# A causal attention and fp8 layer on one Trainium2 core: the later query half goes first in the matmul stream, and three projections become float32r products of high and low parts

## The chip, the core and the metric

One NeuronCore of one Trainium2 chip runs the whole program. The metric is the time of one launch on the device in microseconds (us). The kernel before took 2901.68 us (median of 3 runs, 2892.88 to 2904.8).

## The reference, cut to what matters

The input is a batch of 16 sequences of 1024 rows and 256 columns, float32. Per sequence:

```python
qkv = x @ (sigma_qkv / sigma(W_qkv) * W_qkv)          # 256 -> 768
q, k, v = split into 16 heads of 16
att = softmax(where(causal, q @ k.T * 16 ** -0.5, -max))
o = (att @ v) @ (sigma_proj / sigma(W_proj) * W_proj) # 256 -> 256
x1 = layernorm(x + o)
xq = fp8_e4m3(clip(x1 / input_scale, -448, 448)) * input_scale
result = layernorm(x1 + xq @ (weight * weight_scale).T + bias)
```

The rounding to fp8 in the middle asks that everything ahead of it is close to float32: a bfloat16 projection is not enough.

## The kernel before, in words

A first block (`weights_block`) loads the weights, works out the two spectral norms and leaves scaled weights in SBUF. The second (`layers_block`) is one long program without loops, written out from a plan. Its engines run in order, each its own list, and meet at semaphores.

**Attention** works on groups of 4 heads, 4 groups per sequence, 64 in all. A group has two query halves of 512 (`c` = 0 and 1) and 12 steps (`STEPS`, L243): half 0 with 4 key tiles of 128, then half 1 with 8. A step makes scores of 4 heads (L850, up to 512 columns each, three PSUM banks in turn), their exponentials on ScalarE (L976), a causal cut of the diagonal block on GpSimd (L1166), and two steps later (`LAG`) the product with V into one PSUM bank (L869). After the last step of a half, ScalarE evacuates that bank (L983), TensorE transposes it (an `out` job, L898), VectorE divides by the sums and SyncE stores it to a scratch in DRAM (L780).

The exponent needs each row's maximum first, from a first product of Q and K (L882), 38 jobs (`MAXIMA`) per group, reduced on VectorE (L1059 with the causal mask, L1064 without). They are done for the group ahead while a group's steps run, in the order of the query tiles 0 to 7. GpSimd splits the maxima of one half into three bfloat16 parts (`split`, L1183 to L1190); a `shift` job transposes them (L891), VectorE copies them to `a_shift_t` (L1079), and SyncE writes them with four DMAs (one per head) as three more rows of the Q stack (L773), so that the score product subtracts the maximum by itself. The scores of half `c` wait for these DMAs (`shift_loaded[c]`). Q and K are held as stacks of 96 rows of bfloat16 parts, loaded from scratch with 12 DMAs of 128 KB per group (`load_stacks`, L600) and one of V (L606); there are four such pairs of stacks, and the load for group u + 2 stands in SyncE's list at the beginning of group u.

**Projection** of the sequence two ahead (`project_items`) and **output projection, norms, fp8 and second product** of the sequence behind (`finish_items`) go beside attention, 50 slots over the 4 groups of one sequence. Per half of a sequence (32 halves): the input is transposed (`p_xt`, L906), copied (L986), and multiplied with the Q and K weights in 8 jobs of 256 columns (`p_qk`, L915, two float32 matmuls each), whose results are split into three bfloat16 parts: `p_hi` (ScalarE, L993), `p_left` (VectorE, L1097), `p_mid` (ScalarE, L997), `p_lo` (GpSimd, L1194). Then V in 4 jobs (`p_v`, L920). The finish has `f_ot` (L927, copy L1008), four `f_pj` (L935, float32 with the projection's weights), the norm, the rounding to fp8 with VectorE and GpSimd (L1126 to L1216), `f_qt` (L943), and four `f_ff` (L951 and L954, seven bfloat16 matmuls each).

**The order of the work** is made by `group_events` (attention jobs in proportion to planned costs, with `shift` and `out` at fixed places in the list of `attention_jobs`) and `weave` (slots by a due time in planned cost). All transposes, projections and second products use bank 0 (`X_BANK`); maxima, shifts and outs use banks 1 to 3.

SyncE issues every DMA, on one queue, in the order of the plan.

Of the kernel before, what the change touches and what calls it, by code (L numbers as in the profile page):

```python
# [18 lines left out]
FP32 = mybir.dt.float32  # L19
BF16 = mybir.dt.bfloat16  # L20
# [50 lines left out]
def weights_block(nc, mem, W, A):  # L71

    with ExitStack() as ctx:
# [19 lines left out]
        coef = m.sb("coef", [P, 2])  # L93
        ffn_t = m.sb("ffn_t", [P, KC, D])
# [19 lines left out]
        with nc.Block() as block:  # L114
# [68 lines left out]
            def _(dve):  # L183
# [48 lines left out]
                for c in range(KC):  # L232

                    for part in range(2):
                        nc.vector.tensor_scalar(
                            W["qk"][:, c, :, part * GD:(part + 1) * GD],
                            qkv_raw[:, c, part * D:(part + 1) * D].rearrange("p (g d) -> p g d", g=NG),
                            coef[:, 0:1], None, ALU.mult)
                    nc.vector.tensor_scalar(W["v"][:, c, :], qkv_raw[:, c, 2 * D:3 * D], coef[:, 0:1], None, ALU.mult)
                    nc.vector.tensor_scalar(W["proj"][:, c, :], proj_raw[:, c, :], coef[:, 1:2], None, ALU.mult)  # L240

STEPS = [(c, kt) for c in range(2) for kt in range(HT * (c + 1))]  # L243
# [4 lines left out]
PROBS = 4  # L248
LAG = 2
# [6 lines left out]
COLS = 256  # L256
BETWEEN = 0.95
# [21 lines left out]
def maxima_jobs():  # L279

    out = []
    for qt in range(NT):
# [9 lines left out]
MAXIMA_HALF = sum(qt < HT for qt, *_ in MAXIMA)  # L292
# [3 lines left out]
class Job:  # L296

    number: int
# [9 lines left out]
class Event:  # L309
# [10 lines left out]
    first: bool = False  # L320
    bank: int = 0
# [16 lines left out]
def group_events(u, first=False, last=False):  # L338
# [14 lines left out]
    def lay_jobs():  # L353
        nonlocal jobs_spent
        while todo and jobs_spent * steps_cost <= steps_spent * jobs_cost:
            e = todo[0]
            if e.kind == "out" and len(out) < evacuated_at.get((e.u, e.x), 10 ** 6) + 4 and steps_spent <= steps_cost:
                break
            todo.pop(0)
# [36 lines left out]
def first_maxima():  # L396

    out = [Event("begin", -1), Event("spread", -1)]
    left = {0: MAXIMA_HALF, 1: len(MAXIMA) - MAXIMA_HALF}
    for i, (qt, _, heads, _, n) in enumerate(MAXIMA):  # L400
        e = Event("max", 0, i, 0, heads * (n + 100) / 960, M_BANK, first=i == 0)
# [5 lines left out]
        if i == MAXIMA_HALF + 4:  # L407
            out.append(Event("shift", 0, 0, 0, 0.3, M_BANK))
    return out

def project_items(ahead, h, fills):

    slots = []
# [3 lines left out]
    xt_last = pe  # L419
    slots[1].append(Event("p_load_next", ahead, 0, h, needs=pe))  # L420
    for i in range(NG * 2):
# [866 lines left out]
```

## Time and profile before

| | |
|---|---|
| median of 3 runs | 2901.68 us |
| the profiled execution | 2898.49 us, span 2896.8 us |
| mean granted clock of TensorE | 0.94 of full speed |
| busy share: TensorE, weight loads, VectorE, ScalarE, GpSimd | 88%, 44%, 71%, 65%, 32% |
| matmuls | 17044 |
| DMA | 275 MB, mean 95 GB/s |

TensorE's share is of the whole span, with a start and an end in which it is much less. Whether it is the bound has to be read from a stretch of the steady part, group by group.

### The profile page before, as it was taken

How to read it: one execution, taken by the hardware profiler on the slowest of the kernel's cores; microseconds unless marked ns; L12 is line 12 of the kernel's file. 1: busy time of each engine (PE TensorE's matmuls, PEld its weight loads, DVE VectorE, ACT ScalarE, POOL GpSimd, SP SyncE). 2: the span in 40 equal slices, each digit the busy share in tenths (PEclk: the TensorE clock that was granted, in tenths of full speed). 3: DMA queues.
4: the chain of work that ended last, by engine and by line, in shares of the span. 5: the costliest groups of instructions: out<-in, count | busy, mean ns of one | idle time of the engine just before them, and what ended most of it. 6: DMA issues, size and time to landing. Idle time of an engine off the chain costs nothing.

```text
span 2896.8 us, 52023 instructions
## 1 busy us (share of the span) xinstructions
PE 2545.6 (88%) x17044; PEld 1263.4 (44%) x17044; DVE 2067.5 (71%) x6827; ACT 1897.0 (65%) x4357; POOL 915.3 (32%) x1747
## 2 busy tenths in 40 slices
PE   4369989898998989899898989989898998988885
PEld 3234444444444444444444444444444444433333
DVE  2257678686877868687686868868686876868662
ACT  3147667675776767577676767767676776766563
POOL 1112233233333323333332333333232333323132
PEclk7689999999999999999999999999999999999887
DMA  2564465545545564454556445454654545454301
GB/s 69 95 119 79 89 115 89 117 90 109 94 100 109 88 119 91 106 94 103 105 89 122 90 104 95 106 106 85 123 92 102 99 103 105 84 102 66 76 17 54
DMA packets 266286, 275.26 MB, mean 95 GB/s; under 512 B 87329, under 2 KB 204194, under 8 KB 266018
## 3 DMA queue, kind: packets, MB, share of 16 engines
q1 hardware_dynamic: 266018, 271.93, 48.6%
q8 instruction: 138, 2.26, 0.4%
q14 instruction: 130, 1.06, 0.1%
HBM read 169.61 MB, written 100.66 MB: 93 GB/s over the span
## 4 chain that ended last, share of the span: by engine, by line
PE 62%; DVE 14%; DMA 7%; ACT 6%; POOL 4%; SPq 3%; issue 3%; DVEq 0%; ACTq 0%; POOLq 0%
PE a_s L850 15%; PE a_pv L869 15%; PE a_bank L882 13%; DVE a_masked L1059 6%; DMA a_q<-a_shift_t 6%; PE a_bank L915 5%; PE a_bank L920 4%; PE a_bank L935 3%; PE a_bank L954 3%; ACT a_probs L976 2%; SPq L600 2%; DVE p_left L1097 1%; DVE a_row_part L1064 1%; POOL f_xq L1216 1%; DVE f_magic L1134 1%
## 5 line engine op out<-in xcount | busy, mean ns | idle before, releaser
L976 ACT ACTIVATE a_probs<-a_s 128x512 f32<-128x512 f32 (+3 forms) x3072 | 1407.5, 491 | 649.7 <-PE a_s L850 634.9
L1059 DVE CUSTOM_DVE_ANT_0 a_masked<-a_bank,w_causal 128x128 f32<-128x128 f32 (+3 forms) x2048 | 912.8, 484 | 382.7 <-PE a_bank L882 375.5
L850 PE MATMUL a_s<-a_q,a_k 99*128 99x512 bf16 (+3 forms) x3072 | 1016.6, 337 | 164.9 <-DMA a_q<-a_shift_t 152.6
L882 PE MATMUL a_bank<-a_k,a_q 96*128 96x512 bf16 (+3 forms) x3072 | 846.2, 335 | 33.2 <-DMA a_q<-scratch_qk 22.0
L1064 DVE TENSOR_REDUCE a_row_part<-a_bank 128x1 f32<-128x512 f32 x1024 | 662.8, 683 | 143.1 <-PE a_bank L882 140.5
L869 PE MATMUL a_pv<-a_probs,a_v 128*32 128x512 f32 (+3 forms) x6144 | 665.3, 505 | 29.1 <-POOL a_probs L1166 18.6
L850 PEld LDWEIGHTS a_s<-a_q,a_k 99*128 99x128 bf16 x3072 | 294.2, 98 | 785.8 <-ACT a_probs L976 420.3
L1166 POOL TENSOR_SCALAR_AFFINE_SELECT a_probs<-a_probs 128x512 f32<-128x512 f32 x512 | 331.7, 648 | 853.5 <-ACT a_probs L976 853.2
L882 PEld LDWEIGHTS a_bank<-a_k,a_q 96*128 96x128 bf16 x3072 | 290.2, 100 | 260.8 <-issue 39.4
L1194 POOL TENSOR_TENSOR p_parts<-p_left,p_parts 128x256 bf16<-128x256 f32 x256 | 183.0, 715 | 570.3 <-ACT p_parts L997 570.3
L915 PE MATMUL a_bank<-p_xt,w_qk 128*128 128x256 f32 x1024 | 272.5, 391 | 25.1 <-DVE p_left L1097 13.6
L869 PEld LDWEIGHTS a_pv<-a_probs,a_v 128*32 128x32 f32 x6144 | 122.8, 109 | 277.3 <-issue 181.8
L915 PEld LDWEIGHTS a_bank<-p_xt,w_qk 128*128 128x128 f32 x1024 | 188.2, 195 | 72.9 <-DVE p_left L1097 22.2
L1097 DVE TENSOR_TENSOR p_left<-a_bank,p_parts 128x256 f32<-128x256 f32 x256 | 107.4, 419 | 110.9 <-ACT p_parts L993 110.8
L997 ACT ACTIVATE p_parts<-p_left 128x256 bf16<-128x256 f32 x256 | 106.8, 417 | 94.9 <-DVE p_left L1097 92.0
L993 ACT ACTIVATE p_parts<-a_bank 128x256 bf16<-128x256 f32 x256 | 99.0, 387 | 74.0 <-PE a_bank L915 63.6
L935 PE MATMUL a_bank<-w_proj,f_ot 128*128 128x256 f32 x512 | 141.9, 404 | 6.0 <-ACT f_ot L1008 6.0
L920 PE MATMUL a_bank<-w_v,p_xt 128*128 128x256 f32 x512 | 133.0, 383 | 0.9 <-DVE p_left L1097 0.7
L935 PEld LDWEIGHTS a_bank<-w_proj,f_ot 128*128 128x128 f32 x512 | 98.9, 205 | 28.1 <-issue 9.5
L954 PE MATMUL a_bank<-w_ffn,f_xqt 128*128 128x256 bf16 x768 | 110.8, 283 | 0.0
L1116 DVE BATCH_NORM_STATS2 f_stats<-f_y 128x6 f32<-128x256 f32 x256 | 106.3, 417 | 0.0
L1183 POOL CAST a_shift<-a_row_max 128x16 bf16<-128x16 f32 x128 | 27.3, 213 | 239.2 <-DVE a_row_max L1059 200.7
(101 smaller groups left out, 2044.8 us busy)
## 6 DMA issues: line engine op xcount, KB each, us to landing
scratch_qk<-p_parts SPq DMA_DIRECT2D x96, 512.0 KB, 4.1
a_k<-scratch_qk SPq DMA_DIRECT2D x384, 128.0 KB, 6.8
a_q<-scratch_qk SPq DMA_DIRECT2D x384, 128.0 KB, 7.2
p_x<-L_attn_batch SPq DMA_DIRECT2D x32, 512.0 KB, 7.7
scratch_v<-p_v SPq DMA_DIRECT2D x32, 512.0 KB, 3.5
a_vin<-scratch_v SPq DMA_DIRECT2D x64, 256.0 KB, 9.8
scratch_out<-a_out_n SPq DMA_DIRECT2D x128, 128.0 KB, 2.3
f_x<-L_attn_batch SPq DMA_DIRECT2D x32, 512.0 KB, 4.2
```

The source lines that it names most:

```text
L850: nc.tensor.matmul(s_ps[(HG * s + h) % S_BANKS][:, 0:cols], k_stack[buf][0:STACK, h, kt * P:(kt + 1) * P], q_stack[buf][0:STACK, h, first: ...
L869: last = nc.tensor.matmul(pv_ps[32 * h:32 * h + 32, at:at + cols], v_ones[u % 2][:, kt, h, :], probs[s % PROBS][:, h, 0:cols], start=kt == ...
L882: last = nc.tensor.matmul(into[:, i * n:(i + 1) * n], q_stack[buf][0:ROWS, h0 + i, qt * P:(qt + 1) * P], k_stack[buf][0:ROWS, h0 + i, k0:k ...
L915: last = nc.tensor.matmul(into[:, 0:COLS], W["qk"][:, c, g, :], p_x_t[:, c, cols], start=c == 0, stop=c == KC - 1)
L920: last = nc.tensor.matmul(into[:, 0:D], p_x_t[:, c, x * P:(x + 1) * P], W["v"][:, c, :], start=c == 0, stop=c == KC - 1)
L935: last = nc.tensor.matmul(into[:, 0:D], f_o_t[:, c, x * P:(x + 1) * P], W["proj"][:, c, :], start=c == 0, stop=c == KC - 1)
L954: last = nc.tensor.matmul(into[:, 0:D], x_qt[:, c, x * P:(x + 1) * P], W["ffn"][:, part, c, :], start=False, stop=(c, part) == (KC - 1, 2))
L976: nc.scalar.activation(probs[s % PROBS][:, h, 0:cols], s_ps[(HG * s + h) % S_BANKS][:, 0:cols], ACT.Exp, scale=SCALE).then_inc(exp_done, 1)
L1059: last = nc.vector.tensor_tensor_reduce(out=masked[job.bank][:, i * cols:(i + 1) * cols], in0=from_bank[:, i * cols:(i + 1) * cols], in1=W ...
L1064: last = nc.vector.tensor_reduce(to, from_bank[:, 0:heads * cols].rearrange("p (h k) -> p h k", h=heads), AX.X, ALU.max)
L1166: nc.gpsimd.affine_select(out=block_, in_=block_, compare_op=ALU.is_ge, fill=0.0, base=0, pattern=[[0, HG], [1, P]], channel_multiplier=-1 ...
L1194: nc.gpsimd.tensor_tensor(part[:, 2], p_left[x % 2][:], part[:, 1], ALU.subtract).then_inc(p_lo_ready, 1)
```

## The change

1. `STEPS` and `MAXIMA` take query half 1 first, half 0 after it. The counts that semaphores are compared with follow (`2 * group + 1 - x` for `2 * group + x`). The finish works on half 1 first as well.
2. The `shift` of half 1 of the group ahead stands six maxima jobs into the early half, near the end of the group before; that of half 0 fourteen jobs into the group itself. The `out` jobs are moved likewise.
3. Three Q and K stacks in place of four. The load for group u + 2 waits until the last scores of group u - 1, and not the first.
4. `p_qk`, `p_v` and `f_pj` multiply float32r operands. Weights and input are split into a high part (a copy rounded to float32r) and a low part (the rest), and a product is high x high + high x low + low x high. `p_qk` is now 4 pairs of jobs of 512 columns, three matmuls each; `p_v` and `f_pj` six matmuls of 256 columns. New are `p_xt_hi`, `f_ot_hi` (ScalarE) and `p_xt_lo`, `f_ot_lo` (GpSimd), two of each per half of a sequence.
5. `p_hi`, `p_left`, `p_mid` and `p_lo` take 512 columns at a time, 4 of each per half.
6. One `full` semaphore per bank; `a_masked` in bfloat16; `f_scaled` is gone and its work is done in `f_y1`, so that the first `f_add1` waits for the fp8 rounding of the half before.
7. The planned cost `BETWEEN` goes from 0.95 to 0.7, that of a float32 job from 0.95 to 0.65.

```diff
-STEPS = [(c, kt) for c in range(2) for kt in range(HT * (c + 1))]
+STEPS = [(c, kt) for c in (1, 0) for kt in range(HT * (c + 1))]
+STACKS = 3
-BETWEEN = 0.95
+PRODUCTS = ((0, 0), (0, 1), (1, 0))
+BETWEEN = 0.7
...
-    for qt in range(NT):
+    for qt in list(range(HT, NT)) + list(range(HT)):
...
-    out[0].first = True
-    out.insert(22, Event("out", 0, 0, 0, 0.9, M_BANK))
-    out.insert(MAXIMA_HALF + 9, Event("shift", 1, 0, 0, 0.3, M_BANK))
-    out.insert(10, Event("out", -1, 1, 0, 0.9, M_BANK))
-    out.insert(7, Event("shift", 0, 1, 0, 0.3, M_BANK))
+    out[0].first = out[MAXIMA_LATE].first = True
+    out.insert(MAXIMA_LATE + 6, Event("shift", 1, 1, 0, 0.3, M_BANK))
+    out.insert(MAXIMA_LATE + 3, Event("out", 0, 1, 0, 0.9, M_BANK))
+    out.insert(14, Event("shift", 0, 0, 0, 0.3, M_BANK))
+    out.insert(8, Event("out", -1, 0, 0, 0.9, M_BANK))
...
-        pe = Event("p_xt", ahead, c, h, 0.55, fills)
-        slots.append([pe, Event("p_xt_copy", ahead, c, h, needs=pe)])
+        pe = array_event("p_xt", ahead, c, h, 0.55, fills)
+        slots.append([pe, ev("p_xt_copy", c, pe), ev("p_xt_hi", c, pe), ev("p_xt_lo", c)])
...
-    for i in range(NG * 2):
-        pe = Event("p_qk", ahead, i, h, 0.95, fills, needs=xt_last)
-        slots.append([pe, Event("p_hi", ahead, i, h, needs=pe), Event("p_left", ahead, i, h, needs=pe),
-                      Event("p_mid", ahead, i, h, needs=pe), Event("p_lo", ahead, i, h)])
+    for g in range(NG):
+        pe = array_event("p_qk", ahead, g, h, 0.65, fills)
+        slots.append([pe])
+        slots.append([array_event("p_qk_more", ahead, g, h, 0.65, needs=pe), ev("p_hi", g, pe), ev("p_left", g, pe),
+                      ev("p_mid", g, pe), ev("p_lo", g)])
...
-                                sp.wait_ge(scores_ready, EXPS * (NG * it + u - 1) + 1)
+                                sp.wait_ge(scores_ready, EXPS * (NG * it + u))
...
-                    if e.kind == "p_qk":
+                    if e.kind in ("p_qk", "p_qk_more"):
+                        c = int(e.kind == "p_qk_more")
+                        into = bank[(made or job).bank]
                         if x == 0:
-
-                            pe.wait_ge(free[made.bank], made.after)
-                        g, cols = x // 2, slice(x % 2 * COLS, x % 2 * COLS + COLS)
-                        for c in range(KC):
-                            last = nc.tensor.matmul(into[:, 0:COLS], W["qk"][:, c, g, :], p_x_t[:, c, cols],
-                                                    start=c == 0, stop=c == KC - 1)
-                        last.then_inc(full, 1)
+                            pe.wait_ge(p_xt_lo_ready, KC * half_number(e, it) + c + 1)
+                        for w_part, x_part in PRODUCTS:
+                            last = nc.tensor.matmul(into[:], W["qk"][:, w_part, c, x, :], p_x_parts[:, x_part, c, :],
+                                                    start=(c, w_part, x_part) == (0, 0, 0),
+                                                    stop=(c, w_part, x_part) == (1, 1, 0))
+                        if c == 1:
+                            last.then_inc(full[made.bank], 1)
...
                     if e.kind == "f_pj":
                         if x == 0:
-
-                            pe.wait_ge(free[made.bank], made.after)
+                            pe.wait_ge(f_ot_lo_ready, KC * (half_number(e, it) + 1))
                         for c in range(KC):
-                            last = nc.tensor.matmul(into[:, 0:D], f_o_t[:, c, x * P:(x + 1) * P], W["proj"][:, c, :],
-                                                    start=c == 0, stop=c == KC - 1)
+                            for w_part, o_part in PRODUCTS:
+                                last = nc.tensor.matmul(into[:, 0:D], f_o_parts[:, o_part, c, x * P:(x + 1) * P],
+                                                        W["proj"][:, w_part, c, :],
+                                                        start=(c, w_part, o_part) == (0, 0, 0),
+                                                        stop=(c, w_part, o_part) == (1, 1, 0))
...
+                    if e.kind == "f_ot_hi":
+                        act.wait_ge(free[made.bank], made.after)
+                        nc.scalar.activation(f_o_parts[:, 0, x, :], f_o_t[:, x, :], ACT.Copy).then_inc(f_ot_hi_ready, 1)
...
+                    if e.kind == "f_ot_lo":
+                        pool.wait_ge(f_ot_hi_ready, KC * n + x + 1)
+                        nc.gpsimd.tensor_tensor(f_o_parts[:, 1, x, :], f_o_t[:, x, :],
+                                                f_o_parts[:, 0, x, :].bitcast(FP32), ALU.subtract
+                                                ).then_inc(f_ot_lo_ready, 1)
```

`p_v` changes as `f_pj` does, and `p_xt_hi` and `p_xt_lo` are written as `f_ot_hi` and `f_ot_lo`.

## Rows read from the trace of the kernel before

**Rows 1.** The page: busy us (share of the span) and instructions by engine.

```profile
PE 2545.6 (88%) x17044; PEld 1263.4 (44%) x17044; DVE 2067.5 (71%) x6827; ACT 1897.0 (65%) x4357; POOL 915.3 (32%) x1747
```

**Rows 2.** Busy time by stretch: five groups of heads in a row, from 1422.40 us on.

```profile
core 0: us, PE busy (x) PEld busy (x) DVE busy (x) ACT busy (x) POOL busy (x), PEclk, DMA share, GB/s
1422.40:1461.70 39.30, 37.48 (x274) 18.48 (x273) 34.01 (x107) 27.30 (x65) 16.29 (x26) 1.00 0.54 98
1461.70:1501.50 39.80, 39.25 (x262) 19.62 (x261) 33.16 (x112) 31.67 (x75) 14.09 (x31) 1.00 0.50 83
1501.50:1540.90 39.40, 38.14 (x273) 19.30 (x272) 30.59 (x103) 28.86 (x68) 15.57 (x29) 1.00 0.26 80
1540.90:1590.60 49.70, 39.99 (x261) 19.82 (x260) 30.73 (x103) 29.56 (x67) 11.09 (x25) 0.90 0.75 133
```

**Rows 3.** Waits of TensorE: who waited for whom, us, times, longest.

```profile
PE a_s L850 <- DMA a_q<-a_shift_t: 152.6, 19, 9.9
PE a_bank L915 <- DVE p_left L1097: 13.6, 21, 4.5
```

**Rows 4.** SyncE's issues around the long group's stall, in order of time.

```profile
1541.31 0.36 SPq L801 DMA_DIRECT2D scratch_v<-p_v  x1
...
1548.16 0.42 SPq L606 DMA_DIRECT2D a_vin<-scratch_v  x1
...
1549.66 2.76 SPq L773 DMA_DIRECT2D a_q<-a_shift_t  x4
```

**Rows 5.** The chain that ended last, at that stall.

```profile
1551.78 9.80 DMA a_q<-a_shift_t
```

**Rows 6.** Busy time by stretch, in the stall and behind it; columns as in rows 2.

```profile
1552.00:1562.00 10.00, 0.37 (x1) 0.13 (x2) 0.71 (x2) 0.00 (x0) 0.12 (x1) 0.69 0.95 193
1562.00:1566.00 4.00, 4.00 (x16) 1.22 (x15) 1.77 (x4) 1.79 (x3) 1.42 (x5) 0.50 0.02 4
```

**Rows 7.** TensorE in order of time: start, us, and what.

```profile
1523.08 1.03 PE L915 MATMUL a_bank<-p_xt,w_qk 128*128 128x256 f32 x4
1523.95 0.38 PE L850 MATMUL a_s<-a_q,a_k 99*128 99x512 bf16 x1
...
1616.72 0.82 PE L954 MATMUL a_bank<-w_ffn,f_xqt 128*128 128x256 bf16 x6
1617.37 0.38 PE L850 MATMUL a_s<-a_q,a_k 99*128 99x512 bf16 x1
...
1445.73 0.60 PE L898 MATMUL a_bank<-w_ident,a_out_t 128*128 128x128 f32 x4
1446.16 0.38 PE L850 MATMUL a_s<-a_q,a_k 99*128 99x512 bf16 x1
```

**Rows 8.** Groups of instructions, shapes apart: busy us, mean ns of one, idle before.

```profile
L915 PEld LDWEIGHTS a_bank<-p_xt,w_qk 128*128 128x128 f32 x1024 | 188.2, 195 | 72.9 <-DVE p_left L1097 22.2 <-ACT p_xt L986 14.4 <-issue 1.3
L1212 POOL TENSOR_TENSOR f_scaled<-f_scaled,f_magic 128x512 f32<-128x512 f32 x64 | 81.9, 1280 | 25.8 <-DVE f_magic L1134 25.8
L986 ACT ACTIVATE p_xt<-a_bank 128x512 f32<-128x512 f32 x64 | 38.0, 597 | 40.1 <-PE a_bank L906 39.9
```

**Rows 9.** All engines in order of time: the first output projection of a sequence.

```profile
1546.39 0.65 ACT L1008 ACTIVATE f_ot<-a_bank 128x512 f32<-128x512 f32 x1
1548.19 1.03 PE L935 MATMUL a_bank<-w_proj,f_ot 128*128 128x256 f32 x4
```

**Rows 10.** TensorE in order of time: last steps of a group, first of the next.

```profile
1534.87 0.28 PE L850 MATMUL a_s<-a_q,a_k 99*128 99x256 bf16 x1
...
1540.92 0.38 PE L850 MATMUL a_s<-a_q,a_k 99*128 99x512 bf16 x1
```

**Rows 11.** A shift in order of time; from the DMA issues, a small one's landing.

```profile
1522.31 0.39 PE L891 MATMUL a_bank<-w_ident_b,a_shift 128*12 128x128 bf16 x4
...
1523.18 2.74 SPq L773 DMA_DIRECT2D a_q<-a_shift_t  x4
...
w_bias<-bias_parts SPq DMA_DIRECT2D x3, 0.5 KB, 1.7
```

More of the change, by code:

```diff
@@ L320 @@
     first: bool = False
+    array: bool = False
     bank: int = 0
@@ L688, in layers_block @@
         evacuated = m.sem("a_evacuated")
-        full = m.sem("a_full")
+        full = [m.sem(f"a_full{i}") for i in range(BANKS)]
         free = [m.sem(f"a_free{i}") for i in range(BANKS)]
@@ L809, in handle @@
                     if e.kind == "f_load_o" and h == 0:
-                        sp.wait_ge(full, made.number + 1)
+                        sp.wait_ge(full[made.bank], made.after)
                         load_output(b, 1)
@@ L885, in handle @@
                                                     start=i == 0, stop=i == heads - 1)
-                        last.then_inc(full, 1)
+                        last.then_inc(full[job.bank], 1)
                     if e.kind == "shift":
-                        pe.wait_ge(split_step, 4 * (2 * group + x + 1))
+                        pe.wait_ge(split_step, 4 * (2 * group + 1 - x + 1))
                         for t in range(HT):
@@ L893, in handle @@
                                                        W["ident_b"][:])
-                        last.then_inc(full, 1)
+                        last.then_inc(full[job.bank], 1)
                     if e.kind == "out":
-                        pe.wait_ge(evacuated, 2 * group + x + 1)
+                        pe.wait_ge(evacuated, 2 * group + 1 - x + 1)
                         for t in range(HT):
@@ L899, in handle @@
                                                        W["ident"][:])
-                        last.then_inc(full, 1)
+                        last.then_inc(full[job.bank], 1)
                     if e.kind == "p_xt":
@@ L945, in handle @@
                                     x_q[:, t, c * P:(c + 1) * P], W["ident_b"][:])
-                        last.then_inc(full, 1)
+                        last.then_inc(full[job.bank], 1)
                     if e.kind == "f_ff":
@@ L956, in handle @@
                                                         stop=(c, part) == (KC - 1, 2))
-                        last.then_inc(full, 1)
+                        last.then_inc(full[job.bank], 1)
                 run(handle)
@@ L1050, in handle @@
                         from_bank = bank[job.bank]
-                        if e.first and not start_of_all:
-                            dve.wait_ge(split_step, 4 * (2 * group - 1))
-                        dve.wait_ge(full, job.number + 1)
+                        if e.first and qt < HT and not start_of_all:
+                            dve.wait_ge(split_step, 4 * 2 * group)
+                        dve.wait_ge(full[job.bank], job.after)
                         heads_of = slice(h0, h0 + heads)
@@ L1074, in handle @@
                     if e.kind == "shift":
-                        dve.wait_ge(full, job.number + 1)
+                        dve.wait_ge(full[job.bank], job.after)
                         if not start_of_all:
@@ L1081, in handle @@
                     if e.kind == "out":
-                        dve.wait_ge(full, job.number + 1)
+                        dve.wait_ge(full[job.bank], job.after)
                         view = bank[job.bank][:].rearrange("p (t h d) -> p t h d", t=HT, h=HG)
@@ L1109, in handle @@
                             dve.wait_ge(stored, 16 * n + 16)
-                        dve.wait_ge(full, made.number + 1)
+                        dve.wait_ge(full[made.bank], made.after)
                         nc.vector.tensor_tensor(y2[:, x, :], bank[made.bank][:, 0:D], x1[h][:, x, :], ALU.add
```

212 lines of the change are left out of this document (116 added, 96 removed).

## The prediction

> **What bounds the kernel now.** I read the page first, then the waits of TensorE, then busy time group by group, and last the order in time around the one large wait.
>
> The page has TensorE busy for 88% of the span, VectorE 71%, ScalarE 65%, GpSimd 32% [rows 1]. That is an average with a slow start and end in it. Cut into groups, three of four take 39.3, 39.8 and 39.4 us and hold 37.5 to 39.3 us of busy TensorE: in them TensorE is the bound, and what is taken off it comes off the time. VectorE is next, 34.0 us busy of 39.3 in one of them. The fourth group takes 49.7 us, has no more work than its neighbours (39.99 us, part of it at half clock) and a mean granted clock of 0.90 [rows 2].
>
> The list of waits says what is in that group: the scores wait for the DMA that writes the shift rows, 152.6 us in 19 waits, longest 9.9 [rows 3]. Nothing else that TensorE waits for is a tenth of it, apart from the input loads of the start. The chain shows one such wait, 9.80 us from the last issue on [rows 5]. SyncE issued the four shift DMAs at 1549.66, right behind V's store at 1541.31 (512 KB), the 13 loads of a group (1.8 MB, the last at 1548.16) and two further loads of 512 KB [rows 4]. The DMA engines are 0.95 busy throughout the stall [rows 6]: these small writes queue behind some 3 MB. After it TensorE works for about 4.4 us at the granted clock 0.50, that is at 1.2 GHz, having been idle for 10 us [rows 6].
>
> **What the change takes away.**
> (a) The stall. Half 1 now comes first, and its shift rows are written near the end of the group before, when the group's loads have long landed. Half 0's rows are sent about 0.36 of a group in, behind the loads, but their scores come only after the eight steps of half 1. Four short steps are left at the end, 12 us, so with a group of 38 us they are needed at about 26 us. In the long group the loads were through 20.7 us after its start (1540.9 to 1561.6) [rows 2, 5]. Five us of room: that wait goes, 152.6 us. It goes with its half clock: 4.4 us at half rate cost at most 2.2 us per stall; the long groups without their wait are only about 0.8 us longer than their neighbours (49.7 less 9.8 against 39.4 gives 0.5) [rows 2, 5]. I take 1.5 for 15 stalls, 23 us. With three stacks the load for group u + 2 starts at group u's begin in every group, not earlier as in three of four now. It is needed one group (38 us) later and took 20.7 us at its worst, so it costs nothing unless that cover is gone.
>
> (b) Float32 products. A job of two float32 matmuls of 256 columns is four records and holds TensorE for 0.87 us (1523.08 to 1523.95), 0.43 us per matmul. Six bfloat16 matmuls of 256 columns, each with weights of its own, hold it for 0.65 us (1616.72 to 1617.37), 0.108 each [rows 7]. No row shows a float32r matmul. The lower bound is bfloat16's 0.108 us per 256 columns; the upper is float32's 0.43. Below 0.108 is excluded, as that row streams back to back. I take 0.11, as float32r is one record of one pass and the row nearest to that is bfloat16's. Per half sequence, 16 + 8 + 8 matmuls at 0.43 are 13.9 us (8 jobs of `p_qk`, 4 of `p_v`, 4 of `f_pj`, at 0.87). After it, 24 matmuls of 512 columns at 0.215 and 48 of 256 at 0.11 are 10.4. The difference is 3.4 us, times 32 halves 109 us, all on the bounding engine.
>
> **What it adds.**
> (c) The first `f_pj` of a sequence now waits for copy, high and low part. Now it starts at 1548.19, 1.15 us after the copy ends at 1547.04 [rows 9]. Then ScalarE needs another 0.6 us, after an exponential or not, and GpSimd 1.28 us [rows 8]: it would start at about 1549.5, 1.3 us late, 16 times, 21 us. (Bounds: 0 and 3 us each.) The other half's transposes stand five slots ahead of their use, and `p_qk` needs the low parts two slots later: hidden by three other slots' work.
> (d) Half 1's shift must land within what is left of the group. By the planned costs, its transposes come after the first score of step 10. In the trace a group has 6.05 us from that score to the next group's first (1534.87 to 1540.92) [rows 10]; less 0.4 for cheaper jobs and 0.3 for what lies ahead, 5.3 are left. From the transposes to the first issue are 0.87 us, to the fourth 3 x 0.69 more, and a small DMA lands in 1.7: 4.6 us, up to 5.1 behind a VectorE instruction [rows 11]. It just fits. I count 0.2 us for each of 64 groups, 13 us (bounds 0 and 2 us each).
> (e) Bank 0 is held over two slots by a `p_qk` pair, and its copies are twice as long; TensorE already loses 13.6 us to this [rows 3]. GpSimd has eight instructions of 1.28 us per half in place of eight of half the width [rows 8], which may delay a causal cut, and VectorE has little room in some groups. 20 us (0 to 90).
> (f) More weight preparation, and an unhidden high and low part at the end: 10 us (0 to 20).
> ScalarE gains four copies of 0.6 us per half and loses four starts; `a_masked` in bfloat16 changes no instruction's columns; the per-bank semaphores release the same instructions: nothing, hidden under TensorE.
>
> **Sum.** The profiled execution took 2898.5 us (span 2896.8), 3 less than the median of the runs. 2898.5 - 152.6 - 23 - 109 + 21 + 13 + 20 + 10 = 2678; I forecast 2680.
>
> **The rivals.**
> *Slower: a float32r product costs more than a bfloat16 one.* Its place is the 96 units of 256 columns per half (24 x 2 + 48). At 0.215 each, as a float32 record streams (0.87 over four) [rows 7], they take 20.6 us in place of 10.4: 326 us more, 3006. It decides from the price p per unit at which 2680 + 32 x 96 x (p - 0.11) reaches 2898: 0.18 us. For it: float32 operands stream at two columns' time per column in each record. Against: three products at that rate would be 1.5 times float32's own time. Chance 0.07.
> *Slower: the weight loads are not hidden.* There are 72 loads per half in place of 64, each behind a product half as long. A float32 load and 128 columns repeat in 0.11 us (four in 1445.73 to 1446.16), so a load costs at most that. If each stood alone, 72 x 0.11 is 7.9 us per half, 253 us: 2930. Against it: loads of 195 ns on record run under passes 0.215 apart with no gap [rows 7, 8]. Chance 0.04. The Trainium skill, "TensorE: Matmul & The Clock Gate", section "Measured speedup vs the span model", lets a weight load overlap a matmul in flight only where the row groups differ; by that rule every load of a full array would stand alone and this rival would be the outcome, and the rows of `p_qk` speak against it.
> *The gain of (b) is absorbed.* VectorE is 34.0 of 39.3 us busy in one group of four, and bank 0 is served in chains of ScalarE and VectorE. If groups stay at 39.4, 2680 + 100 = 2780. Chance 0.14.
> *Half 1's shift is late in every group*, by 2 us, because of a VectorE backlog, an issue ahead of it, or a shorter end of the group: 64 x 1.8 = 115 us, 2795. For it: a margin of 0.2 to 0.7 us against a path of five steps. Chance 0.14.
> *The stall only moves* to half 0's shift or to the input's transposes, because the loads start later in three groups of four: 10 us per sequence, 2680 + 165 = 2845. Chance 0.03.
> *Two of the last three together*, about 2900, no change: 0.03. (About 0.5% is what a measurement of this kernel can tell from no change.)
>
> **How the numbers follow.** The forecast, 2680, has 0.55. Faster by over 0.5%: 0.55 + 0.14 + 0.14 + 0.03 = 0.86. Within 0.5%: 0.03. Slower: 0.07 + 0.04 = 0.11. The range goes down to 2610, where (c) to (f) cost nothing and the half clock 2.2 us per stall, and up to 2840, which takes in the absorbed gain, the late shift, and (c) and (e) at their upper ends.
>
> **What would show it.** Right: no wait of some 10 us for `a_q<-a_shift_t`, a granted clock near 1.0 in the steady part, groups of about 37.8 us, one record of about 0.11 us pitch per 256 columns of `p_v` and `f_pj`, a wait of about 1.3 us at the first `f_pj` (on GpSimd). Wrong: a pitch of 0.2 us or more in those records; groups still near 39.4 with VectorE above 90%; a wait for `a_q<-a_shift_t` in each of 64 groups, at its beginning; or a long wait at half 0's first scores.

## The result, and the profile after

The change took the time from 2900.4 us (median of 4 runs beside it, 2892.9 to 2904.8) to 2721.3 us (2719.7 to 2722.8): a ratio of 0.9385, 95% interval 0.9364 to 0.9406, 6.2% faster. The forecast was 2680, so 179 us came off where 218 were expected from the profiled execution. The range (2610 to 2840) holds the result.

The page of the kernel after, busy us by engine:

```profile
span 2718.0 us, 52061 instructions
PE 2444.6 (90%) x17300; PEld 1193.7 (44%) x17300; DVE 2056.3 (76%) x6705; ACT 1928.1 (71%) x4228; POOL 1040.7 (38%) x1747
```

Against [rows 1] TensorE lost 101 us of busy time, but the span lost 179. GpSimd grew by 125 us: its eight instructions per half are now 512 columns wide.

Busy time by stretch, kernel after: five groups of heads in a row, columns as in [rows 2] (which announces five groups and shows four, those of one sequence):

```profile
1285.30:1325.60 40.30, 37.28 (x264) 18.15 (x263) 30.34 (x100) 30.59 (x67) 15.23 (x27) 1.00 0.63 128
1325.60:1364.70 39.10, 37.02 (x275) 17.68 (x274) 33.96 (x107) 28.59 (x63) 18.10 (x26) 1.00 0.52 96
1364.70:1404.00 39.30, 38.04 (x269) 18.79 (x268) 32.85 (x110) 32.42 (x74) 15.93 (x30) 1.00 0.48 82
1404.00:1442.90 38.90, 36.92 (x278) 18.40 (x277) 30.41 (x103) 28.05 (x64) 15.44 (x27) 1.00 0.61 127
1442.90:1485.10 42.20, 38.90 (x264) 18.51 (x263) 30.37 (x102) 30.62 (x67) 15.23 (x27) 0.96 0.59 123
```

The group of 49.7 us is gone. Four groups are now 40.3 + 39.1 + 39.3 + 38.9 = 157.6 us, against 168.2 in [rows 2]. But the other three did not fall from some 39.4 to 37.8, as forecast. TensorE's busy time did fall, and it stands idle for more of each group. Before, four groups held 154.9 us busy, so 13.3 idle, of which 9.8 were the stall and 3.5 all the rest. Now they hold 149.3 busy and 8.3 idle. **The rest of the idle time went from 3.5 to 8.3 us per sequence.** The last row is the first group of the next sequence: it has the same work as the first row, takes 1.9 us longer and has a granted clock of 0.96.

The waits of TensorE after: total us, times, longest. Left out are those of the start and the end and most under 7.

```profile
PE a_bank L961 <- POOL f_oparts L1233: 27.3, 17, 7.2
PE a_bank L919 <- ACT a_out_t L1011: 27.0, 30, 1.5
PE a_pv L890 <- POOL a_probs L1197: 24.7, 16, 3.3
...
PE a_bank L919 <- DVE a_row_part L1095: 18.5, 15, 1.4
PE a_s L871 <- ACT a_probs L1004: 15.2, 28, 1.3
PE a_bank L912 <- DVE a_row_max L1090: 12.6, 30, 0.7
...
PE a_s L871 <- DMA a_q<-a_shift_t: 1.3, 1, 1.3
```

The wait of [rows 3], 152.6 us for the shift rows, is 1.3 us, once, in the first group. In its place there is no large wait but some nine small ones per sequence, 0.4 to 1.5 us long, which with a few shorter ones make the 8.3 us. Three of these rows belong to attention's own transposes, the `out` jobs (L919) and the `shift` jobs (L912): 27.0 + 18.5 + 12.6 = 58.1 us. In the kernel before, the one such row of over 4 us was

```profile
PE a_bank L891 <- DVE a_row_max L1059: 4.1, 14, 0.4
```

**Half 1's shift.** All engines in order of time, kernel after, at the end of a group (the next begins with the score at 1364.66):

```profile
1358.60 0.39 PE L912 MATMUL a_bank<-w_ident_b,a_shift 128*12 128x128 bf16 x4
...
1359.93 2.69 SPq L794 DMA_DIRECT2D a_q<-a_shift_t  x4
```

From the transposes to the next group's first score are 6.1 us (forecast 5.3). The first issue comes 1.3 us behind them and the fourth ends at 1362.62. The last of the four small writes has landed at 1363.7, by the time at which the trace shows its semaphore reached: 5.1 us, the upper end of the forecast path. That leaves 1.0 us. At the four group ends of this sequence the margins are 1.2, 3.5, 1.0 and 1.0 us. The path isn't the same at each: it takes 4.8 to 6.6 us, and the longest, 6.6, meets a lead of 7.6. Half 0's shift landed 6.1 us before its scores in the fifth group (1463.6 against 1469.7), where 5 were forecast.

**The first output projection.** All engines in order of time, kernel after, in the first group of a sequence:

```profile
1292.20 0.66 ACT L1037 ACTIVATE f_ot<-a_bank 128x512 f32<-128x512 f32 x1
...
1292.90 0.63 ACT L1041 ACTIVATE f_oparts<-f_ot 128x512 fp32r<-128x512 f32 x1
...
1293.61 1.27 POOL L1233 TENSOR_TENSOR f_oparts<-f_ot,f_oparts 128x512 fp32r<-128x512 f32 x1 [2.32 <-ACT f_oparts L1041]
...
1295.02 0.93 PE L961 MATMUL a_bank<-w_proj,f_oparts 128*128 128x256 f32 x6 [1.15 <-POOL f_oparts L1233]
```

It is the chain that was forecast, copy, high part, low part, and TensorE idles 1.15 us for its last link.

**A float32r job.** TensorE in order of time, kernel after:

```profile
1428.38 0.27 PE L871 MATMUL a_s<-a_q,a_k 99*128 99x256 bf16 x1
1428.41 0.94 PE L936 MATMUL a_bank<-p_xparts,w_qk 128*128 128x512 f32 x3
1429.18 0.23 PE L871 MATMUL a_s<-a_q,a_k 99*128 99x128 bf16 x1
```

Records of TensorE overlap, so a job is measured from start to start of its neighbours, less the columns of the matmul before it: 1429.18 - 1428.38 - 0.11 = 0.69 us. The median over the trace is 0.71, the same for three matmuls of 512 columns and for six of 256, which are the same 1536 columns: 0.119 us per 256 columns, where 0.11 was taken.

### The profile page after: what moved, and what is told of

It is laid out like the page before. It is cut to its first block, busy times and chain, and to the rows that moved or that the text cites. A ratio compares the mean times of both kernels' runs of the same rounds, so it can differ in the third digit from the quotient of the medians.

```text
span 2718.0 us, 52061 instructions
## 1 busy us (share of the span) xinstructions
PE 2444.6 (90%) x17300; PEld 1193.7 (44%) x17300; DVE 2056.3 (76%) x6705; ACT 1928.1 (71%) x4228; POOL 1040.7 (38%) x1747
## 4 chain that ended last, share of the span: by engine, by line
PE 68%; ACT 12%; DVE 7%; POOL 5%; issue 4%; DMA 2%; SPq 1%; ACTq 0%; POOLq 0%; DVEq 0%
PE a_pv L890 18%; PE a_s L871 17%; PE a_bank L903 14%; PE a_bank L936 5%; ACT a_probs L1004 4%; PE a_bank L961 3%; PE a_bank L944 3%; PE a_bank L982 3%; DVE p_left L1128 2%; PE a_bank L919 2%; ACT p_parts L1024 2%; DVE a_masked L1090 2%; POOL f_xq L1256 1%; PE a_bank L912 1%; ACT f_y L1049 1%
## 5 line engine op out<-in xcount | busy, mean ns | idle before, releaser
L1090 DVE CUSTOM_DVE_ANT_0 a_masked<-a_bank,w_causal 128x128 bf16<-128x128 f32 (+3 forms) x2048 | 909.8, 485 | 208.9 <-PE a_bank L903 202.7
L871 PE MATMUL a_s<-a_q,a_k 99*128 99x512 bf16 (+3 forms) x3072 | 994.0, 333 | 22.3 <-ACT a_probs L1004 15.2
L890 PE MATMUL a_pv<-a_probs,a_v 128*32 128x512 f32 (+3 forms) x6144 | 659.7, 501 | 31.6 <-POOL a_probs L1197 24.7
L936 PE MATMUL a_bank<-p_xparts,w_qk 128*128 128x512 f32 x768 | 255.2, 445 | 15.0 <-POOL p_xparts L1228 11.1
L1224 POOL TENSOR_TENSOR p_parts<-p_left,p_parts 128x512 bf16<-128x512 f32 x128 | 148.2, 1158 | 245.2 <-ACT p_parts L1027 245.2
L936 PEld LDWEIGHTS a_bank<-p_xparts,w_qk 128*128 128x128 f32 x768 | 137.2, 194 | 49.7 <-POOL p_xparts L1228 9.7
L961 PE MATMUL a_bank<-w_proj,f_oparts 128*128 128x256 f32 x768 | 130.4, 309 | 27.3 <-POOL f_oparts L1233 27.3
L1128 DVE TENSOR_TENSOR p_left<-a_bank,p_parts 128x512 f32<-128x512 f32 x128 | 88.5, 691 | 83.0 <-ACT p_parts L1024 80.3
L944 PE MATMUL a_bank<-w_v,p_xparts 128*128 128x256 f32 x768 | 127.8, 304 | 4.0 <-DVE p_left L1128 4.0
L961 PEld LDWEIGHTS a_bank<-w_proj,f_oparts 128*128 128x128 f32 x768 | 107.6, 198 | 46.5 <-issue 31.9
L1228 POOL TENSOR_TENSOR p_xparts<-p_xt,p_xparts 128x512 fp32r<-128x512 f32 x64 | 81.7, 1279 | 106.2 <-ACT p_xparts L1018 106.2
L919 PE MATMUL a_bank<-w_ident,a_out_t 128*128 128x128 f32 x512 | 80.7, 280 | 45.6 <-ACT a_out_t L1011 27.0
L944 PEld LDWEIGHTS a_bank<-w_v,p_xparts 128*128 128x128 f32 x768 | 104.4, 193 | 17.2 <-DVE p_left L1128 5.7
```

The lines of the kernel that those rows point to most:

```text
L871: nc.tensor.matmul(s_ps[(HG * s + h) % S_BANKS][:, 0:cols], k_stack[buf][0:STACK, h, kt * P:(kt + 1) * P], q_stack[buf][0:STACK, h, first: ...
L890: last = nc.tensor.matmul(pv_ps[32 * h:32 * h + 32, at:at + cols], v_ones[u % 2][:, kt, h, :], probs[s % PROBS][:, h, 0:cols], start=kt == ...
L936: last = nc.tensor.matmul(into[:], W["qk"][:, w_part, c, x, :], p_x_parts[:, x_part, c, :], start=(c, w_part, x_part) == (0, 0, 0), stop=( ...
L944: last = nc.tensor.matmul(into[:, 0:D], p_x_parts[:, x_part, c, x * P:(x + 1) * P], W["v"][:, w_part, c, :], start=(c, w_part, x_part) == ...
L961: last = nc.tensor.matmul(into[:, 0:D], f_o_parts[:, o_part, c, x * P:(x + 1) * P], W["proj"][:, w_part, c, :], start=(c, w_part, o_part) ...
L1090: last = nc.vector.tensor_tensor_reduce(out=masked[job.bank][:, i * cols:(i + 1) * cols], in0=from_bank[:, i * cols:(i + 1) * cols], in1=W ...
```

## The experiments

Twelve kernels. Each ratio is to the kernel before on the same chip, whose median was 2897 to 2899 us each time; with it stands the 95% interval. Half-clock time is the time at the lower clock level, 1.2 GHz, start and end of the program included. It is worked out from the mean granted clock, 2 x (1 - clock) x span: 348 us before (0.940), 185 us after (0.966).

**1. Everything but the products.** The new order and three stacks, but float32 products and no high and low parts. The rest of the change, as the 512-column parts and the planned costs, is kept:

```
-for w_part, x_part in PRODUCTS:
-    last = nc.tensor.matmul(..., W["v"][:, w_part, c, :], ...)
+last = nc.tensor.matmul(into[:, 0:D], p_x_t[:, c, x * P:(x + 1) * P],
+                        W["v"][:, c, :], start=c == 0, stop=c == 1)
```

> The new order, three stacks, half-1-first and all waits as in the changed kernel, but projection and output projection are float32 products again (one matmul of 512 or 256 columns where there were three), and the high and low parts of the input are gone. Theory (the float32r products save TensorE time and the engine is the bound): at a pitch of 0.117 us per 256 columns the products save 13.9 - 11.2 = 2.7 us per half, 86 us in all, of which some 20 us go back to waits for the low parts; so this kernel is slower than the changed one by 50 to 85 us, 2770 to 2805. It keeps no long wait for the shift DMAs. Rival (the products' gain is absorbed by other engines): 2715 to 2740.

2743.5 us, 0.947 [0.944, 0.950], between the two ranges that were expected. All but the products gives 155 us, and the products on top of it only 22. Groups of this kernel, each of the four places of a sequence once (its third, fourth, first, second):

```profile
1220.00:1260.40 40.40, 39.29 (x252) 17.74 (x250) 32.65 (x110) 31.54 (x72) 13.52 (x28) 1.00 0.47 80
1260.40:1299.80 39.40, 37.98 (x268) 18.05 (x267) 30.49 (x101) 28.14 (x63) 15.32 (x27) 1.00 0.60 128
1461.20:1501.80 40.60, 38.36 (x252) 17.37 (x251) 30.47 (x103) 29.12 (x63) 10.50 (x23) 1.00 0.62 125
1501.80:1541.10 39.30, 37.47 (x267) 17.32 (x266) 33.65 (x105) 27.42 (x61) 15.50 (x24) 1.00 0.52 95
```

Together 159.7 us, 153.1 busy, 6.6 idle. So of the 4.8 us of new idle time some 3 are there without the products, and some 1.7 come with them. With them the busy time falls by 3.8 us, and the groups by only 2.1. Attention's transposes wait here as in the kernel after, 27.0 + 16.8 + 14.1 = 57.9 us, so these waits don't come from the products:

```profile
PE a_bank L914 <- ACT a_out_t L998: 27.0, 30, 1.5
...
PE a_bank L914 <- DVE a_row_part L1080: 16.8, 15, 1.2
...
PE a_bank L907 <- DVE a_row_max L1075: 14.1, 30, 0.8
```

**2 and 3. The old order with the later loads, then with the products too.** Run 2 is the kernel before with the loads' wait moved to where three stacks would put it:

```
-sp.wait_ge(scores_ready, EXPS * (NG * it + u - 1) + 1)
+sp.wait_ge(scores_ready, EXPS * (NG * it + u))
```

Run 3 has that, three stacks and the float32r products, in jobs of 256 columns, in the old order.

> The kernel before with one number changed: the load of group u + 2 waits for the last scores of group u - 1, as three stacks ask for, in the old order (half 0 first). Theory (the small shift DMAs queue behind the group's 1.8 MB, and only the new order keeps them apart): half 1's scores come 12.4 us into the group, the loads of the other three groups take some 14 to 18 us from its start, so a wait of 3 to 6 us appears in each of some 48 groups that have none now: 3040 to 3200 us. Rival (the long wait has to do with the stores of the sequence's end only): 2895 to 2915.

> The float32r products, three stacks and late loads of the changed kernel in the old order of steps, maxima and shifts, with the eight 256-column jobs of before for Q and K (six matmuls each). Theory: e2 less what the products save (60 to 85 us), that is, slower than the kernel before. Rival (the products carry most of the result): 2800 or less.

Run 2: 3055.5 us, 1.054 [1.051, 1.056]. Run 3: 3116.9 us, 1.075 [1.073, 1.078]. TensorE's waits in run 2, then in run 3:

```profile
PE a_s L850 <- DMA a_q<-a_shift_t: 263.5, 61, 9.8
```

```profile
PE a_s L866 <- DMA a_q<-a_shift_t: 248.4, 61, 9.3
PE a_bank L931 <- POOL p_xparts L1222: 69.5, 32, 9.9
```

In the old order later loads bring the shift wait in nearly every group, so three stacks rest on the new order. Run 3 missed its expectation on the other side: 61 us slower than run 2 where 60 to 85 less were expected. It has a new wait of its own, for the input's low parts (69.5 us), and a clock of 0.910 against 0.921, which is 561 us of half-clock time against 483. That these two took more than the products gave is a reading of the trace, and no run takes them apart. Run 3 doesn't price the products.

**4. What float32r itself costs.** The same parts and weights in bfloat16:

```
-"w_v", [P, 2, KC, D], FP32R)     -p_x_parts = ... FP32R)
+"w_v", [P, 2, KC, D], BF16)      +p_x_parts = ... BF16)
```

> The changed kernel with high and low parts and weights held in bfloat16 in place of float32r: the same count of matmuls and copies, so the products keep only some 16 bits. Theory A (a float32r matmul streams as a bfloat16 one but loses some 0.01 us to its longer weight load): pitch 0.108 in place of 0.117, 10 to 30 us faster than the changed kernel, 2690 to 2711. Rival B (no difference in kind): 2716 to 2726. Rival C (a float32r load is much dearer where jobs begin): 50 us faster or more, below 2670.

2705.5 us, 0.933 [0.931, 0.935]: 16 us less. TensorE in order of time in this kernel:

```profile
794.68 0.27 PE L871 MATMUL a_s<-a_q,a_k 99*128 99x256 bf16 x1
794.80 0.81 PE L936 MATMUL a_bank<-p_xparts,w_qk 128*128 128x512 bf16 x3
795.45 0.22 PE L871 MATMUL a_s<-a_q,a_k 99*128 99x128 bf16 x1
```

The job takes 0.65 us here (median 0.66) against 0.71: 0.055 us more for float32r in 1536 columns. Is that paid once, when the job starts, or in each matmul? Run 8 below has a third of the job, one float32r matmul of 512 columns:

```profile
1333.31 0.27 PE L871 MATMUL a_s<-a_q,a_k 99*128 99x256 bf16 x1
1333.34 0.48 PE L936 MATMUL a_bank<-p_xparts,w_qk 128*128 128x512 f32 x1
1333.66 0.23 PE L871 MATMUL a_s<-a_q,a_k 99*128 99x128 bf16 x1
```

It takes 1333.66 - 1333.31 - 0.11 = 0.24 us, a third of 0.71. A third of the bfloat16 job is 0.22, and with 0.055 paid once it would be 0.27. So most of the difference lies in each matmul, some 8% per column, and not in the start of a job. A float32r weight load takes 194 ns against 99 for bfloat16; whether that is the reason no run shows.

**5, 6 and 12. Moving one piece of the plan.** Run 5 lets the output transposes come later, run 6 puts an empty slot between the second `f_ot` and the first `f_pj`, and run 12 does both:

```
-    ... and len(out) < evacuated_at.get(..., 10 ** 6) + 4):
+    ... and len(out) < evacuated_at.get(..., 10 ** 6) + 9):
```

```
+front0.insert(2, [])
 slots = front0 + p0[:10] + front1[:2] + back0 + ...
```

> The changed kernel with one planning number: an `out` job stands at least 9 places behind its evacuation in the plan, not 4. Theory (the new order puts the transposes of the output right behind ScalarE's evacuation, which costs TensorE 27 us in 30 waits and, in some sequences, a stretch at half clock at the end of the first group): that wait goes, 2721 - 27 - 10 gives 2670 to 2700. Rival (the waits only move on to the next user of banks 1 to 3): 2712 to 2725.

> The changed kernel with one empty slot between the transposes `f_ot` of a sequence's first half and its first `f_pj`, so that the low part has one slot (some 3 us) more. Theory (the low part costs 1.15 us once per sequence): the wait on f_oparts goes from 27 us to 10 or less, 2700 to 2708. Rival (the wait stands where another would come anyway): 2715 to 2725.

> The changed kernel with e5's and e6's edits together. e6 alone gave 2702, e5 alone moved the waits on. Theory (the two act on different places): 2690 to 2702. Rival (the plan's order shifts and the waits return elsewhere, as in e5): 2700 to 2720.

Run 5: 2719.7 us, 0.938 [0.937, 0.940], no change. Waits of TensorE in run 5:

```profile
PE a_bank L903 <- DVE a_row_part L1095: 25.1, 23, 3.1
...
PE a_s L871 <- ACT a_probs L1004: 23.7, 43, 2.2
...
PE a_bank L903 <- POOL a_probs L1197: 11.5, 13, 0.9
```

The 27.0 and 18.5 us ahead of the `out` transposes are gone, and these stand in their place (6.7, 15.2 and 0.2 us before this edit, so 38 us more). Run 6: 2701.8 us, 0.932 [0.931, 0.933], 20 us less, at the time expected, but not for the reason expected. Waits of TensorE in run 6:

```profile
PE a_s L872 <- ACT a_probs L1005: 41.1, 67, 1.3
PE a_pv L891 <- POOL a_probs L1198: 33.9, 28, 3.3
PE a_bank L962 <- POOL f_oparts L1234: 27.3, 17, 7.2
...
PE a_bank L920 <- ACT a_out_t L1012: 1.7, 4, 0.8
```

The wait that the slot was to fill is unchanged, 27.3 us. The slot shifted the rest of the plan against the groups. With that the waits ahead of the `out` transposes fell from 45.5 to 2.5 us in all, those for the exponentials and the cuts rose by 35, and the time fell by 20: one expectation met with its mechanism wrong. A plan moved by one slot is thus worth as much as the 22 us of the products in run 1, so those 22 hold for this plan, and a difference of this size between two runs doesn't tell its cause by itself. Run 12: 2708.5 us, 0.934 [0.933, 0.936], no better than run 6. Run 6 is the fastest kernel here that leaves no work out.

**7. The price of missing the margin.** Half 1's shift four places later in the plan:

```
-out.insert(MAXIMA_LATE + 6, Event("shift", 1, 1, ...))
+out.insert(MAXIMA_LATE + 10, Event("shift", 1, 1, ...))
```

> The changed kernel with the shift of half 1 four maxima jobs later in the group before (10 in place of 6 into the early half). In the changed kernel its rows land 1.0 to 1.2 us before the next group's first scores in three groups of four, and 3.5 in the fourth; four maxima of 512 columns are 3.8 us by planned cost. Theory (that landing has little room): a wait of about 2.6 us at the start of three groups of four, 0.3 in the fourth, 130 us and some half clock: 2820 to 2900. Rival (room is larger than it looks): 2720 to 2750.

3021.8 us, 1.042 [1.041, 1.044]: 300 us slower than the kernel after, and well beyond what was expected. Wait of TensorE in run 7, then busy time by stretch behind one of these waits:

```profile
PE a_s L871 <- DMA a_q<-a_shift_t: 216.6, 64, 4.6
```

```profile
1299.50:1302.90 3.40, 3.40 (x15) 1.03 (x16) 1.60 (x3) 1.68 (x3) 0.00 (x0) 0.61 1.04 155
1302.90:1306.30 3.40, 3.40 (x24) 1.99 (x23) 2.67 (x11) 2.23 (x5) 0.00 (x0) 0.89 1.07 119
```

The wait came in each of the 64 groups, 3.4 us on average. This one was followed by a stretch at a granted clock of 0.61 and then 0.89, that is with part of it at 1.2 GHz, and every group has such a part. Half-clock time over the run rose from 185 to 477 us (clock 0.921). 300 / 64 = 4.7 us per group for a wait of 3.4.

**8 to 11. Who absorbs the gain.** Run 8 computes only the product of the high parts, and leaves out the two with a low part; the low parts are still made. Run 9 is the kernel after with GpSimd's low parts computed for 16 of 512 columns. Run 10 has both edits. Run 11 is run 8 with VectorE's unmasked maxima taken over half of the columns:

```
-PRODUCTS = ((0, 0), (0, 1), (1, 0))                  (8, 10, 11)
+PRODUCTS = ((0, 0),)
-tensor_tensor(p_x_parts[:, 1, x, :], ...)            (9, 10)
+tensor_tensor(p_x_parts[:, 1, x, 0:16], ...)
-... "p (h k) -> p h k", h=heads), AX.X, ALU.max)     (11)
+... "p (h k) -> p h k", h=heads)[:, :, 0:cols // 2], AX.X, ALU.max)
```

> The changed kernel with only the high x high product of the three: p_qk, p_v and f_pj lose two thirds of their matmuls, everything else stays (the low parts are made and waited for, and left out of the result). TensorE loses 2/3 of 11.4 us per half, 243 us. Theory A (TensorE alone is the bound): 2470 to 2510. Theory B (in the groups with the norms VectorE is 87% busy and waits fill in, so part of what TensorE saves is absorbed, as with the float32r products): 2550 to 2640. Theory C (nearly all is absorbed): over 2660.

> The changed kernel with GpSimd's three low parts (of the input, of the attention output, and of Q and K) made for 16 of 512 columns only; the rest of these parts stays zero and is left out of the result. All waits and all other work stay. GpSimd loses about 8 x 1.2 us per half, 300 us of its 1041. Theory A (the low parts' length on GpSimd is what absorbs: it holds up the first f_pj, 27 us, and the causal cuts, 25 us): 2660 to 2690. Theory B (VectorE and ScalarE absorb; GpSimd only shows in these two rows): 2695 to 2715.

> e8 (only high x high products) with the low parts made for 16 of 512 columns. e8 took 2601 us where TensorE alone as the bound gave 2470 to 2510. Theory A (GpSimd absorbs): 2500 to 2550. Theory B (it does not): 2575 to 2600.

> e8 (only high x high products) with the maxima without a mask taken over half of their columns (the other half of the keys is left out of these maxima); VectorE loses some 0.27 us in 1024 reductions, 275 us of about 2050. Theory B (VectorE absorbs what TensorE saves in e8): 2500 to 2550. Theory A (GpSimd) or ScalarE: 2580 to 2600.

Run 8: 2601.4 us, 0.898 [0.896, 0.899]. Two of three products are 243 us of TensorE (two thirds of 0.71 us in 512 jobs); taking them away gave 120. Half of what comes off TensorE is lost again. Waits of TensorE in run 8:

```profile
PE a_pv L890 <- POOL a_probs L1197: 51.2, 40, 3.3
PE a_s L871 <- ACT a_probs L1004: 46.5, 113, 1.3
```

Run 9: 2676.7 us, 0.924 [0.922, 0.925]. TensorE's work is whole, only GpSimd is relieved (1040.7 to 797.3 us busy), and 45 us come off. Waits of TensorE in run 9:

```profile
PE a_pv L891 <- POOL a_probs L1198: 9.1, 15, 3.3
...
PE a_bank L962 <- POOL f_oparts L1234: 8.2, 3, 5.8
...
PE a_bank L920 <- DVE a_row_part L1096: 6.2, 15, 0.5
```

Both waits on GpSimd shrank (27.3 to 8.2, 24.7 to 9.1), 35 us of the 45, and one row of the `out` transposes with them (18.5 to 6.2). Run 10: 2554.1 us, 0.881 [0.880, 0.883], 47 less than run 8 and just outside both expected ranges. Run 11: 2592.0 us, 0.894 [0.893, 0.896], only 9 less than run 8, though VectorE lost 234 us of busy time. Its half-clock time is 41 us longer than run 8's (granted clock 0.942 against 0.950), which hides up to 20 us more. **So of the two it is GpSimd's low parts that cost the most time, with GpSimd busy for 38% of the span, and not VectorE's unmasked maxima, with VectorE at 76%.** The low parts are 1.16 to 1.28 us each and stand ahead of causal cuts and of the first output projection. The masked maxima, the larger part of VectorE's work (910 us against 666), were not shortened in any run.

But their cost is a sum beside the products', not what absorbs these. With the low parts short the two products give 123 us (run 9 to run 10), with them whole 120 (the kernel after to run 8): half of 243 in both. By the pages of the kernel after and of run 8, TensorE's busy time fell by 185 us, and its time in the span without work rose from 273 to 339. The half-clock time rose from 185 to 260 us, which at half rate is worth up to 37. So of the 123 us lost some 66 are idle time and up to 37 the clock. The largest new waits in it are those for the exponentials (15.2 to 46.5 us) and for the cuts (24.7 to 51.2). Which engine would have to be faster for the rest no run shows: none took ScalarE's work or the masked maxima away.

## Why the prediction was right, and where it was off

The range held, and the largest term, the stall, went by the mechanism that was forecast. That the number came so near was partly luck. For the products and the new small waits the forecast had 109 - 20 = 89 us off, and the terms worked out below have 80 - 58 = 22. Of this miss of 67 us, 13 came back because (d) cost nothing, and 19 because the start and the end (f) got shorter and not longer.

**(a) The stall: right.** 152.6 us of waits became 1.3. All but the products gave 155 us (run 1), with the half clock and less its new idle time. The room forecast for half 0's shift, 5 us, was 6. That the loads with three stacks cost nothing held, in the new order; without its cover the same wait costs 157 us (run 2).

**The half clock, 23 us: right in kind.** The granted clock rose from 0.940 to 0.966. It wasn't steady near 1.0 as forecast: some first groups of a sequence take 1.6 us more, with a stretch at 0.62. The one of 1442.90 does, behind idle times of 0.7 and 1.46 us (`a_shift` and `a_out_t`). Busy time by stretch behind the second of them, kernel after:

```profile
1476.90:1480.30 3.40, 3.17 (x14) 1.57 (x18) 1.21 (x4) 2.39 (x7) 0.63 (x1) 0.62 0.01 4
```

TensorE in order of time ahead of it:

```profile
1475.01 0.39 PE L912 MATMUL a_bank<-w_ident_b,a_shift 128*12 128x128 bf16 x4 [0.68 <-DVE a_row_max L1090]
...
1477.13 0.63 PE L919 MATMUL a_bank<-w_ident,a_out_t 128*128 128x128 f32 x4 [1.46 <-ACT a_out_t L1011]
```

Six of the 13 sequences of the steady part show it, so in all 16 some 7 x 1.6 = 11 us are given back. In run 5, without the second idle time, no first group shows it, and the run was no faster.

**(b) The products, 109 us: the term that was mis-sized.** A float32r matmul costs 0.119 us per 256 columns and not 0.11, the same one in bfloat16 0.109 (run 4). The float32 job was 0.87 and the new one is 0.71, so a half saves 16 x 0.16 = 2.5 us: 80 us in all. (The forecast's 3.4 should have been 3.5 by its own terms, 13.9 less 10.4, some 2 us in all.) Of these 80 only 22 reached the time (run 1 against the kernel after): per sequence 5.0 us of jobs, of which the busy time shows 3.8 and the groups 2.1.
**(c) The first output projection, 21 us: right.** 27.3 us less the one wait of 7.2 at the end of the program is 20.1 us in 16 waits, by the chain forecast.

**(d) Half 1's shift, 13 us: it cost nothing.** In the group end shown the path took 5.1 us, as forecast at its upper end, and the lead was 6.1 and not 5.3: the last steps didn't get shorter. Where the path took 6.6 us, above the forecast's bound, the lead was 7.6.

**(e) Bank 0, GpSimd, VectorE, 20 us: the step that failed.** Idle time apart from the stall rose from 3.5 to 8.3 us per sequence. Less the 1.2 us of (c), that is 3.6 x 16 = 58 us, where 20 were taken and 90 was the bound. Three of the 4.8 us are there without the products (run 1), and the forecast had no term for these: it looked at bank 0, GpSimd and VectorE, and the new waits stand before attention's own transposes in banks 1 to 3, 58.1 us where the row before was 4.1. The moved `out` and `shift` jobs come so soon behind the copies and maxima they need that TensorE waits for them; placed later, the `out` jobs don't wait (run 5). GpSimd's low parts cost 45 us with (c) among them (run 9), so some 25 of the 58, part of it in the same rows. But such a wait, taken away in one place, comes back in others, so what the transposes' waits are worth stays open: taking away most of them gave nothing in run 5 and 20 us in run 6. That VectorE is what is short was wrong as far as its unmasked maxima go (run 11). GpSimd's part could be seen before: the forecast says that nothing else TensorE waits for is a tenth of the 152.6 us, but the wait for GpSimd's causal cuts was more than that, in the kernel before:

```profile
PE a_pv L869 <- POOL a_probs L1166: 18.6, 14, 4.3
```

**(f) 10 us for the start and the end.** The first scores come at 146.0 us, in run 1 at 142.7 and before at 151.8. From the last group's first score to the end are 98.9 us, in run 1 95.2 and before 102.0. So the products cost 3.3 us of the start and 3.7 of the end, 7 of the 10, but start and end together are 9 us shorter than before. What shortened them no run shows.

**The rivals.** A float32r product at 0.215 us is out: 0.119. Loads that stand alone are out as well, by the same 0.71 us: three loads of 194 ns and three matmuls of 0.213 would need 1.22 one behind the other. The Trainium skill, "TensorE: Matmul & The Clock Gate", lets a load overlap a matmul in flight "only when row_grp differs" (the sentence is in its section "The mechanism"; the prediction named the section behind it). Here full-array loads overlap full-array matmuls, so the measurement decides against that sentence as the prediction used it. It fits what the same section says a few lines earlier, that a load for the background weight buffer is pulled ahead of matmuls in flight. The shift late in every group didn't occur, but run 7 shows that its price, 115 us for 2 us each, was set too low: by run 7's ratio of 4.7 to 3.4 I estimate 64 x 2 x 1.4 = 179 us, if a shorter wait brings the clock down as well, which no run shows. The stall moved nowhere. "The gain of (b) is absorbed" had 0.14 and named groups at 39.4. The four groups make 157.6 us, just 4 x 39.4, so in the groups the case came true: 58 of the 80 us are gone. Its time was added up wrongly. 2780 puts (c) to (f) on top of groups at 39.4, which already hold such waits; by [rows 2] such groups make a sequence 10.6 us shorter, 2898.5 - 16 x 10.6 = 2729. In the same way the forecast's sign of 37.8 us per group left out its own (c) to (e), 54 us in 64 groups, and should have been 38.6.

**The sum, with what was measured:** 2898.5 - 152.6 - 23 - 80 + 20 + 0 + 58 is 2721 before (f), -9, and the clock dips, +11, beside 2721.3. The 23 for the half clock is the forecast's own and wasn't measured by itself, and the last terms are worked out from one sequence, so the agreement is closer than the terms are known.

## What to carry to other kernels

Before counting a saving on the bounding engine in full, look at how much of its idle time is already made of many small waits: here half of what came off TensorE came back as waits of 0.4 to 1.5 us, and as half clock. What is behind them is found by shortening one kind of instruction at a time, not by busy shares: GpSimd's low parts, at 38%, cost 45 us; shortening VectorE's unmasked maxima, at 76%, gave 9, and at most 29 with the clock set apart. And where jobs are moved within a plan, look at what they now wait for: here the transposes' waits went from 4 to 58 us. And a small DMA that must follow a store and a group's loads on one queue is best sent when these have landed; its margin is worth measuring, for a miss costs more than its own length through the clock.

## What was not expected of the hardware

- A wait of 3.4 us at the start of each group brought the granted clock to 0.61 over the next 3.4 us, and half-clock time from 185 to 477 us over the run. Stalls of 9.8 us do so [rows 6]; that one of a third of that does was not expected.
- Idle times of 0.7 and 1.46 us, 2 us apart, were followed by a stretch at 0.62 in some sequences and not in others with nearly the same waits.
- A float32r job costs 0.055 us more than the same job in bfloat16, whether it has three matmuls of 512 columns or six of 256, and a third of the job costs a third of its time (run 8). Its weight loads take 194 ns against 99.
